# A rebuilt head for a conditioned FFN kernel: one conditioning load, and the mix matrices laid out in three steps

**Profile.** The page is one execution under the profiler, slowest core; times in us unless marked ns, Lnnn a source line. Parts: engine busy times, 40 slices in busy tenths (PEclk is TensorE's granted clock), DMA queues, the critical chain, the costliest instruction groups (busy, mean ns, idle before and its releaser), DMA issues.

```text
span 181.7 us, 3418 instructions
## 1 busy us (share of the span) xinstructions
PE 176.3 (97%) x1239; PEld 171.5 (94%) x1239; DVE 110.6 (61%) x387; ACT 84.6 (47%) x182; POOL 98.0 (54%) x86
## 2 busy tenths in 40 slices
PE   7899999999999999999999999999999999999993
PEld 6667989999999999999999999999999999999992
DVE  0558998676555565665555656655556566555583
ACT  4666565577334553453345534533455345433410
POOL 8494995555444445555444455554444555547460
PEclk9999999999999999999999999999999999999998
DMA  6992004343422243443233434443233434221105
GB/s 176 334 350 115 18 16 130 118 132 131 125 90 99 95 130 120 129 132 129 88 103 88 130 128 121 130 130 97 100 83 130 132 119 130 76 72 47 68 4 173
DMA packets 19136, 21.42 MB, mean 118 GB/s; under 512 B 9296, under 2 KB 10320, under 8 KB 19120
## 3 DMA queue, kind: packets, MB, share of 16 engines
q1 hardware_dynamic: 10624, 19.08, 31.5%
q10 hardware_dynamic: 8496, 2.14, 5.1%
HBM read 10.98 MB, written 8.39 MB: 107 GB/s over the span
## 4 chain that ended last, share of the span: by engine, by line
PE 90%; DMA 4%; DVE 2%; ACT 1%; issue 0%; SPq 0%; DVEq 0%
PE ps_o L629 56%; PE ps_y L614 14%; PE ps_o L640 12%; PE ps_o L570 4%; DMA gT_parts<-g_parts 2%; PE ps_o L695 2%; DMA cond_sb<-cond_dram 2%; PE ps_o L610 1%; PE ps_y L582 0%; PE ps_o L701 0%; DVE y_lo L475 0%; PE ps_o L595 0%; ACT y_hi L316 0%; ACT gT L343 0%; DVE xs L554 0%
## 5 line engine op out<-in xcount | busy, mean ns | idle before, releaser
L269 POOL TENSOR_TENSOR xs<-xs,ab_row 128x512 f32<-128x512 f32 x32 | 40.9, 1279 | 67.2 <-ACT ab_row L325 67.2
L629 PE MATMUL ps_o<-proj_hi,y_hi 128*128 128x324 f32 x240 | 58.1, 323 | 0.0
L629 PE MATMUL ps_o<-proj_lo,y_hi 128*128 128x324 f32 x240 | 55.3, 312 | 0.0
L629 PE MATMUL ps_o<-proj_hi,y_lo 128*128 128x324 f32 x240 | 55.0, 310 | 0.0
L272 POOL TENSOR_TENSOR xs<-xs,b_base 128x512 f32<-128x512 f32 x32 | 41.6, 1300 | 4.6
L629 PEld LDWEIGHTS ps_o<-proj_hi,y_lo 128*128 128x128 f32 x240 | 40.5, 188 | 0.0
L629 PEld LDWEIGHTS ps_o<-proj_lo,y_hi 128*128 128x128 f32 x240 | 39.7, 188 | 0.0
L515 DVE TENSOR_TENSOR xs<-ps_o,xs 128x512 f32<-128x512 f32 x30 | 20.7, 691 | 30.9 <-PE ps_o L640 30.9
L629 PEld LDWEIGHTS ps_o<-proj_hi,y_hi 128*128 128x128 f32 x240 | 39.2, 189 | 0.0
L325 ACT ACTIVATE ab_row<-csum,abias 128x512 f32<-128x512 f32 x32 | 23.2, 724 | 34.2 <-issue 34.1
L316 ACT CAST y_hi<-ps_y 128x512 fp32r<-128x512 f32 x31 | 18.2, 586 | 43.9 <-PE ps_y L614 43.9
(11 more groups left out here) (98 smaller groups left out, 168.4 us busy)
## 6 DMA issues: line engine op xcount, KB each, us to landing
xs<-x_in_dram SPq DMA_DIRECT2D x32, 256.0 KB, 2.9
out_dram<-xs SPq DMA_DIRECT2D x30, 256.0 KB, 2.0
proj_raw<-proj_dram SPq DMA_DIRECT2D x4, 388.0 KB, 4.4
gT_parts<-g_parts ACTq DMA_TRANSPOSE x28, 2.3
lb_raw<-lora_b_dram SPq DMA_DIRECT2D x1, 256.0 KB, 5.9
b_base<-b_row_dram SPq DMA_DIRECT2D x1, 256.0 KB, 6.6
wk_raw<-wk_dram SPq DMA_DIRECT2D x1, 192.0 KB, 3.6
out_dram<-xs ACTq DMA_DIRECT2D x2, 81.0 KB, 1.9
```

What stands on the lines that cost most here:

```text
L269: nc.gpsimd.tensor_tensor(xs[:, t, :], xs[:, t, :], ab_row[:, t % 2, :], ALU.add).then_inc(x_ab_done, 1)
L629: mm = nc.tensor.matmul(ps_half(t, h), a[:, t % 2, c, :], b[:, c, h, :], start=(m < 2), stop=(m >= 6 * C - 2), skip_group_check=True)
```

**Timings so far.**

- time, median of 3 runs: 183.38 us (181.91 to 183.38)
- the profiled execution's own time: 183.45 us
- its span in the profile: 181.7 us
- TensorE (PE) busy: 176.3 us, 97%
- VectorE (DVE) busy: 110.6 us, 61%
- ScalarE (ACT) busy: 84.6 us, 47%
- GpSimd (POOL) busy: 98.0 us, 54%
- granted clock, mean: 0.997
- chain that ended last: PE 90%, DMA 4%, DVE 2%, ACT 1%

**Task.**

```python
# x: (128, 32, 512); 8 x 256 rows of 512 in the FFN; E = 8, R = 16
h = gelu(embedding @ W0 + b0); h = gelu(h @ W1 + b1)
att = softmax(h @ W2 + b2)                                  # 128 x 8
agg_w = einsum('bk,koi->boi', att, weight[..., 0]); agg_b = att @ bias_k
y = einsum('boi,bih->boh', agg_w, x) + agg_b[:, :, None]
base_out = einsum('bsd,od->bso', y, W_base) + b_base
weights = sparsemax(einsum('bsd,ed->bse', y, W_router) + b_router)
h = einsum('bsd,edr->bser', y, lora_A)
return x + base_out + einsum('bser,bse,ero->bso', h, weights, lora_B)
```

**Modification.** The conditioning inputs come in one DMA in place of two, and the warming products are 10 and 4 in place of 8 and 3. VectorE takes the logits before it splits `wk`. The mix matrices are laid out for tiles 0 to 3 in the head, ahead of the bias copies on VectorE, for tiles 4 to 7 during tiles 0 and 1 from `agg_late` in SBUF, and for 8 to 31 during tiles 2 to 5, one slot later than before. TensorE mixes tile 1 before it makes the column sums, which wait for GpSimd's sum in two halves. ScalarE makes both copies of `v0` and then rounds the last chunk of the projection; VectorE splits tile 1 before it copies the small column sums and before it makes the low part of chunk 0. The gate of tile 0 is transposed by TensorE, not by a DMA. The low part of `lora_b` is made one slot later, and the delayed LoRA product stands at place 18 of 24 in place of 14.

```diff
     NG = CH // OG
-    EARLY = 8
+    FIRST_TILES, EARLY = 4, 8
     AHEAD = 6
     LAST = TILES - 1
-    TRANSPOSE_AT, LORA_AT, LATE_LORA_AT = 12, 20, 14
-    BY_DMA = range(TILES - 4)
+    TRANSPOSE_AT, LORA_AT, LATE_LORA_AT = 12, 20, 18
+    LATE = range(TILES - 4)
+    BY_DMA = range(1, TILES - 4)
     SMALL = HALF - BH
...
         mixm = sb("mixm", [P, TILES, P])
-        agg_late = sb("agg_late", [P, NG, B - SPT * EARLY])
+        agg_late = sb("agg_late", [P, NG, B - SPT * FIRST_TILES])
         y_hi = sb("y_hi", [P, 2, C, P], F32R)
...
         ps_ex = ps_y_all[:, 0, 136:136 + K]
-        ps_attT, ps_abias = ps_y_all[0:ROWS, 1, 128:128 + B], ps_o_all[:, 3, 384:384 + B]
+        ps_attT, ps_abias = ps_y_all[0:ROWS, 1, 128:128 + B], ps_y_all[:, 0, 256:256 + B]
         ps_warm = ps_o_all[:, 3, 0:2 * P]
-        cond_in, mlp_in, wk_in = sem("cond_in"), sem("mlp_in"), sem("wk_in")
+        cond_in, wk_in = sem("cond_in"), sem("wk_in")
         b_row_in, const_in, lb_in = sem("b_row_in"), sem("const_in"), sem("lb_in")
...
         proj_added, proj_sum_done = sem("proj_added"), sem("proj_sum_done")
-        v0_mm, v0_act, v0_dve = sem("v0_mm"), sem("v0_act"), sem("v0_dve")
+        v0_mm, v0_done = sem("v0_mm"), sem("v0_done")
         proj_lo_done = [sem(f"proj_lo_done{c}") for c in range(C)]
...
-        def late_mix(copy, j, s):
+        def late_mix(copy, first, end, j, s):
             q = slice(CH * s, CH * s + CH)
-            return copy(mixm[q, EARLY:TILES, q].rearrange("p t (g j) -> p j t g", j=OG)[:, j],
-                        agg_late[CH * j:CH * j + CH].rearrange("p g (t s) -> p s t g", s=SPT)[:, s])
+            weights = agg_late[CH * j:CH * j + CH, :, SPT * (first - FIRST_TILES):SPT * (end - FIRST_TILES)]
+            return copy(mixm[q, first:end, q].rearrange("p t (g j) -> p j t g", j=OG)[:, j],
+                        weights.rearrange("p g (t s) -> p s t g", s=SPT)[:, s])
...
-            sp.dma_start(cond_sb[:, 0:FIRST], cond[:, 0:FIRST]).then_inc(cond_in, 16)
+            sp.dma_start(cond_sb[:, :], cond).then_inc(cond_in, 16)
             load_proj(0)
-            sp.dma_start(cond_sb[:, FIRST:], cond[:, FIRST:]).then_inc(mlp_in, 16)
             sp.dma_start(wk_raw[:, :], wk).then_inc(wk_in, 16)
...
             nc.gpsimd.tensor_tensor(proj_sum[:, :, :], raw(0), raw(1), ALU.add).then_inc(proj_added, 1)
-            for c in range(2, C):
+            for c in range(2, C - 1):
                 pool.wait_ge(proj_in[c], 16)
                 pool.wait_ge(proj_added, c - 1)
-                nc.gpsimd.tensor_tensor(proj_sum[:, :, :], proj_sum[:, :, :], raw(c),
-                                        ALU.add).then_inc(proj_added if c < C - 1 else proj_sum_done, 1)
+                nc.gpsimd.tensor_tensor(proj_sum[:, :, :], proj_sum[:, :, :], raw(c), ALU.add).then_inc(proj_added, 1)
+            pool.wait_ge(proj_in[C - 1], 16)
+            pool.wait_ge(proj_added, C - 2)
+            for h in range(2):
+                nc.gpsimd.tensor_tensor(proj_sum[:, h, :], proj_sum[:, h, :], raw(C - 1)[:, h, :], ALU.add).then_inc(proj_sum_done, 1)
             def router_bias(tiles, done):
...
             pool.wait_ge(csum_small_done, 1)
-            pool.wait_ge(mlp_in, 16)
+            pool.wait_ge(cond_in, 16)
             router_bias(slice(0, EARLY), 1)
...
             def hi_gT(t, ps, count):
-                act.wait_ge(gT_mm, count - len(BY_DMA))
+                act.wait_ge(gT_mm, count if t < BY_DMA[0] else count - len(BY_DMA))
                 nc.scalar.copy(gT_hi[:, t % 2, :], ps).then_inc(gT_hi_done, 1)
...
                                  accum_out=esum[:, :]).then_inc(exp_done, 1)
-            for c in range(1, C):
+            for c in range(1, C - 1):
                 hi_proj(c)
             act.wait_ge(mixm_zeroed, 1)
-            lay_out_mix(slice(0, EARLY), quadrants).then_inc(mixm_act, 1)
-            act.wait_ge(v0_mm, 1)
-            nc.scalar.copy(v0[:, 0, :], ps_out(0)[:, 0, 0:HALF]).then_inc(v0_act, 1)
+            lay_out_mix(slice(0, FIRST_TILES), quadrants).then_inc(mixm_act, 1)
+            for h in range(2):
+                act.wait_ge(v0_mm, h + 1)
+                nc.scalar.copy(v0[:, h, :], ps_out(0)[:, h, 0:HALF]).then_inc(v0_done, 1)
+            hi_proj(C - 1)
             hi_y(1)
...
             hi_y(2)
-            part_g(0)
+            hi_gT(0, ps_gT(0), 1)
             late = slice(0, P // 2)
-            nc.scalar.copy(agg_late[late], ps_agg[late, :, SPT * EARLY:]).then_inc(agg_act, 1)
+            nc.scalar.copy(agg_late[late], ps_agg[late, :, SPT * FIRST_TILES:]).then_inc(agg_act, 1)
             scale_csum(1)
+            act.wait_ge(agg_act, 1)
+            for j, s in quadrants[0:4]:
+                late_mix(nc.scalar.copy, FIRST_TILES, EARLY, j, s)
             act.wait_ge(mixm_zeroed, 2)
-            act.wait_ge(agg_act, 1)
             for t in range(1, LAST - 1):
...
                     hi_gT(t, ps_gT(t), t + 1)
-                if t <= 4:
-                    for j, s in quadrants[2 * t - 2:2 * t]:
-                        cp = late_mix(nc.scalar.copy, j, s)
-                    if t == 4:
+                if t == 1:
+                    for j, s in quadrants[4:8]:
+                        cp = late_mix(nc.scalar.copy, FIRST_TILES, EARLY, j, s)
+                    cp.then_inc(mixm_act, 1)
+                elif t <= 5:
+                    for j, s in quadrants[2 * t - 4:2 * t - 2]:
+                        cp = late_mix(nc.scalar.copy, EARLY, TILES, j, s)
+                    if t == 5:
                         cp.then_inc(mixm_act, 1)
...
             nc.vector.tensor_copy(proj_hi[:, 0, :, :], raw(0)).then_inc(proj_hi_done[0], 1)
-            dve.wait_ge(mlp_in, 16)
+            dve.wait_ge(lg_mm, 1)
+            dve.wait_ge(cond_in, 16)
+            nc.vector.tensor_tensor(lg[:, :], ps_lg, b2, ALU.add).then_inc(soft, 1)
+            dve.wait_ge(soft, 1)
+            nc.vector.tensor_reduce(nmx[:, :], lg[:, :], AX_X, ALU.max, negate=True).then_inc(soft, 1)
             dve.wait_ge(wk_in, 16)
                                            ALU.mult, ALU.add).then_inc(wk_split, 1)
-            dve.wait_ge(lg_mm, 1)
-            dve.wait_ge(mlp_in, 16)
-            nc.vector.tensor_tensor(lg[:, :], ps_lg, b2, ALU.add).then_inc(soft, 1)
-            dve.wait_ge(soft, 1)
-            nc.vector.tensor_reduce(nmx[:, :], lg[:, :], AX_X, ALU.max, negate=True).then_inc(soft, 1)
             dve.wait_ge(exp_done, 1)
...
+            dve.wait_ge(agg_mm, 1)
+            dve.wait_ge(mixm_zeroed, 1)
+            lay_out_mix(slice(0, FIRST_TILES), quadrants).then_inc(mixm_dve, 1)
             dve.wait_ge(abias_mm, 1)
                 nc.vector.tensor_copy(abias[q, :, 0], ps_abias[q].rearrange("p (t s) -> p s t", s=SPT)[:, s]).then_inc(abias_done, 1)
-            dve.wait_ge(agg_mm, 1)
-            dve.wait_ge(mixm_zeroed, 1)
-            lay_out_mix(slice(0, EARLY), quadrants).then_inc(mixm_dve, 1)
-            dve.wait_ge(v0_mm, 2)
-            nc.vector.tensor_copy(v0[:, 1, :], ps_out(0)[:, 1, 0:HALF]).then_inc(v0_dve, 1)
-            lo_proj(0)
-            dve.wait_ge(csum_mm, 1)
-            nc.vector.tensor_copy(csum_small, ps_csum_small).then_inc(csum_small_done, 1)
...
             lo_y(1)
+            dve.wait_ge(csum_mm, 1)
+            nc.vector.tensor_copy(csum_small, ps_csum_small).then_inc(csum_small_done, 1)
+            lo_proj(0)
             dve.wait_ge(ones8_set, 1)
...
                     late = slice(P // 2, P)
-                    nc.vector.tensor_copy(agg_late[late], ps_agg[late, :, SPT * EARLY:]).then_inc(agg_dve, 1)
+                    nc.vector.tensor_copy(agg_late[late], ps_agg[late, :, SPT * FIRST_TILES:]).then_inc(agg_dve, 1)
+                    dve.wait_ge(agg_dve, 1)
+                    for j, s in quadrants[0:4]:
+                        late_mix(nc.vector.tensor_copy, FIRST_TILES, EARLY, j, s)
+                elif t == 1:
                     dve.wait_ge(lb_hi_done, 1)
                                             ALU.subtract).then_inc(lb_lo_done, 1)
+                    for j, s in quadrants[4:8]:
+                        cp = late_mix(nc.vector.tensor_copy, FIRST_TILES, EARLY, j, s)
+                    cp.then_inc(mixm_dve, 1)
                     dve.wait_ge(mixm_zeroed, 2)
-                    dve.wait_ge(agg_dve, 1)
-                elif t <= 4:
-                    for j, s in quadrants[2 * t - 2:2 * t]:
-                        cp = late_mix(nc.vector.tensor_copy, j, s)
-                    if t == 4:
+                elif t <= 5:
+                    for j, s in quadrants[2 * t - 4:2 * t - 2]:
+                        cp = late_mix(nc.vector.tensor_copy, EARLY, TILES, j, s)
+                    if t == 5:
                         cp.then_inc(mixm_dve, 1)
-                if t - 1 in BY_DMA:
+                if t - 1 in LATE:
                     finish(t - 1)
-                if t not in BY_DMA and t < LAST - 2:
```

(33 more changed lines are left out.)

**Forecast.** With TensorE busy for 97% of the span, only the head and tiles 1 and 2 could move the end. Projection 1 -0.2, gate -0.3, stall +0.5, fast rate -0.3: -0.3 us on 183.38, so 183.1 us, range 181.5 to 184.5.

**Outcome.** Slower: a run takes 2.4% more time than it did.

The changed kernel took 188.31 us (median of 4, 186.15 to 189.30) against 182.94 us for the kernel before in the same comparison. The ratio is 1.024, 95% interval 1.018 to 1.030: slower, and the interval leaves open whether by more than 2%. Its span is 187.4 us against 181.7 us, so it shows the losses at their largest.

A forecast was written before the change was run, and what follows sets the result against it.

The forecast's parts named there:

- hold the attention back: Head: exponential's table load and the weight split, now behind the logits on VectorE, delay the attention; no separate size given.
- the mix of tile 1: Head: tile 1 would be mixed at 12.6 to 13.1 us, against 14.62 before.
- tile 1's projection: After tile 1's mix: starts at 16.7 to 17.2 us against 17.46, as column sums and tile 0's product now follow it.
- just about when TensorE asks: Matrices of tiles 4 to 7: filling them from SBUF ends about when TensorE needs them; no term in the sum.
- The low part of lora_b: VectorE, 1.43 us long, comes after tile 3's split near 24.5 to 25.2 us; first LoRA product stalls 0 to 1.0 us.
- The prediction's way to slower: VectorE: extra copies, late lb_lo and first low parts stack up; projection 2 and mix 4 wait 1.5 us more, 184.9 us.
- TensorE's rate only as a gain: Head: with TensorE's gap filled the fast rate may come sooner and pull the small sums forward, -0.3 us.
- TensorE never waits from about 30 us on: After the head: TensorE has no waits and unchanged work per tile, so only the head and tiles 1 and 2 matter.
- Tile 0's gate, transposed by TensorE: First LoRA product: its 0.32 us wait for tile 0's transposed gate goes, entered as -0.3 us.
- GpSimd's low parts of chunks 2 and 3: Projection 1 needs them, behind the small column sums; they took 3.14 us, so it ends only 0 to 0.4 us earlier.
- where 0 to 0.4 was forecast: Projection 1 would end only 0 to 0.4 us earlier than before, entered as -0.2 us.
- a forecast of no measurable change: Whole kernel: -0.3 us on 183.38, with a chance of 0.78 for a time within 1%.

**Why the prediction was wrong.**

**The outcome.** The forecast was 183.1 us, in a range of 181.5 to 184.5 us, with slower by over 1% at 0.09. The changed kernel took 188.31 us, 2.4% more than before (interval 1.8 to 3.0%). The main cause is that VectorE's operations on SBUF were held up by GpSimd's additions. With two edits that keep two groups of them apart from GpSimd's, the split of `wk` put back ahead of the logits and four copies read from PSUM instead of SBUF, the changed kernel took 183.21 us, 1.001 times the kernel before (0.998 to 1.005).

**The split of wk: the step that failed first.** The prediction noted that VectorE's two operations that split `wk` now came behind the logits and hold the attention back, but its forecast had no room for them to take longer than the 1.23 us of before: in an execution where they took just that in their new place, the mix of tile 1 came at 12.27 us, ahead of the forecast of 12.6 to 13.1 us. In the profiled execution of the changed kernel they took 1.86 and 1.92 us, because the first of them now began at 6.97 us, when GpSimd began to add up the projection's chunks (6.99 to 8.55 and 8.69 to 10.24 us). So that mix came at 14.95, and tile 1's projection, forecast for 16.7 to 17.2, at 18.91. With the split alone put back they came at 12.12 and 16.08 us, and the kernel took 185.83 us. The forecast of the order of work was thus fair; the duration of one pair was wrong by 2.55 us. Moving that pair alone in the kernel before cost 1.0% (0.7 to 1.3%).

**The copies for tiles 4 to 7: the second.** The prediction let the filling of these matrices from SBUF end "just about when TensorE asks", and its sum has no term for what stands behind them on VectorE. VectorE's first four took 3.09 us beside GpSimd's additions; the next four, from SBUF with GpSimd idle, took 0.81 us, and four of the same size from PSUM took 0.89 us beside an addition. With the first four alone read from PSUM the kernel took 184.64 us. The held copies also delayed the routing of tile 1, which they stand ahead of, to 26.11 us.

**The low part of lora_b: right in kind, wrong in size.** The prediction had the first LoRA product stall by 0 to 1.0 us; it stalled 2.32 us. But the new place of that operation costs nothing by itself: with the four copies from PSUM it ended at 24.15 us and no wait was left. The prediction's way to slower, a backlog on VectorE worth 1.5 us more, pointed to the right engine, but took it for too many operations, not for ones that were blocked.

**The clock: a loss that was not in the sum.** The prediction counted TensorE's rate only as a gain, and that part came: six passes of the first tile took 2.05 us instead of 3.23. The granted clock reads 1.00 in both heads, so the records do not tell whether the clock made that difference. After the wait of 2.32 us, however, the granted clock fell to 0.50 for some 3.5 us, and the way from the mix of tile 4 to that of tile 5 took 1.1 us longer than before. The clock is likely the smaller part: with the split of `wk` put back, one execution kept a mean granted clock of 1.000 and took 185.53 us, the three others, at 0.988 to 0.991, 185.76 to 186.17 us. Only the one of 186.17 us has a trace, with the same wait of 2.32 us; that the others had it is not shown.

**Waits behind the head: a step that failed, at a small price.** The prediction said that TensorE never waits from about 30 us on and that its work per tile is left alone. The mix of tile 8 waited 0.67 us for ScalarE's copies for tiles 8 to 31, which now end one slot later, and the spacing of the tiles fell from 5.18 to 5.14 us. The two about cancel over the kernel, which is luck.

**What held.** Tile 0's gate, transposed by TensorE, no longer makes the LoRA product wait. GpSimd's low parts of chunks 2 and 3 still limit projection 1 (TensorE waited 0.16 us for them). Without the two hold-ups tile 3 was mixed 0.87 us earlier than before, where 0 to 0.4 was forecast, and the median time did not change measurably, so a forecast of no measurable change describes what is left. Its reasons do so only in part: the head gained more than forecast, and two waits for ScalarE's copies, of 0.49 and 0.66 us, took most of it back.

**The mechanism.** The held operations ended 0.05 to 0.55 us after the GpSimd operation beside them, and one copy between two additions took 0.19 us: they were blocked, not slowed. All of them took their data from SBUF alone. VectorE's low part of tile 2 of y, which reads one operand from PSUM and one from SBUF, took its usual 0.68 us at 20.76 us, in the midst of GpSimd's work from 19.01 to 22.14 us. The Trainium skill, page "SBUF — State Buffer", section "Who interferes with whom", says this of a pair of SBUF ports that VectorE and GpSimd share: a VectorE copy or `tensor_scalar` in a two-port mode, or an instruction with two SBUF inputs, contends for it, and the loser fully blocks; by that rule, the trace agrees. Four copies from PSUM took 0.89 us beside an addition. The Trainium skill, page "VectorE: DVE Perf Modes", section "Why PSUM operands drop a tier", says that an operand in PSUM rules out that mode, which agrees too.

The trace of the kernel before already had the sign. Two copies of 32x192 from SBUF took 1.76 us where GpSimd's work ran beside them from 24.38 us on, and 0.69 us one tile later, with GpSimd idle from 29.81 to 31.73 us:

```profile
24.50 1.76 DVE L205 COPY mixm<-agg_late 32x192 f32<-32x192 f32 x2
...
29.99 0.69 DVE L205 COPY mixm<-agg_late 32x192 f32<-32x192 f32 x2
```

The 1.43 us that the prediction took as the length of `lora_b`'s low part was such a held duration as well: it began at 20.41 us beside an addition that ran from 20.00 to 21.29 us. Free of one, the same operation took 0.68 us.

**What the sum gives.** From 1.024, putting the split of `wk` back alone leads to 1.015, and reading the four copies from PSUM alone to 1.011: 0.9 and 1.3 points of 182.9 us, or some 1.6 and 2.5 us. Together they lead to 1.001, 4.1 us less, so as far as intervals of about half a point to either side can tell, the two losses add. How often the split of `wk` is held up in the changed kernel was not measured: it hangs on the landing of the second chunk, and one execution with the split in its new place escaped.

**What to carry to other kernels.**

Before moving a VectorE operation, look at what GpSimd does at its new time, and at whether the old trace has the same kind of operation at two different lengths. If the operation takes all its data from SBUF, price it as ending with the GpSimd operation it meets; if there is a choice, read from PSUM or put it where GpSimd waits. And where an operation starts close to a DMA's landing, one profile doesn't tell what it costs: here the same order of work gave 3.78 us, 2.40 us and 1.23 us for the same pair of operations in three kernels.

**What the runs showed of the hardware that was not expected.**

- A VectorE copy of 32x32 f32 from SBUF took 0.19 us between GpSimd's additions, and 1.21 and 1.23 us when it began beside one. Four such copies took 0.81 us with GpSimd idle.
- It goes the other way too: where VectorE's subtraction of 128x512 from SBUF began at 23.47 us, just ahead of GpSimd's addition at 23.51, it took 0.68 us and the addition 1.79 us, against 1.28 us for the same addition in the changed kernel. A recorded lead of a few hundredths does not settle who pays, though: that subtraction led by 0.04 us and was not held, while the first operation of the split of `wk`, in the changed kernel, led by 0.02 us (6.97 against 6.99) and took 1.86 us in place of 0.48.
- TensorE was idle for 2.96 us ahead of the attention's transposition, and the matmuls behind it ran fast (six passes in 1.90 us); after the later wait of 2.32 us the granted clock fell to 0.50. The length of the last wait alone did not tell whether the clock would fall.
- The fall of the clock seems to cost less than the 1.1 us that the trace suggests: four runs of the kernel with the split of `wk` put back took 185.53 us with a mean clock of 1.000 and 185.76 to 186.17 us with 0.988 to 0.991. That is one run against three.
